# First attention of a two-block model as a deeper tile pipeline, with its affine part in ScalarE's copies and the Newton steps on VectorE

## What was changed

The pipeline starts one step earlier and each engine's order in a step is new: rows are normalised up to three tiles ahead. ScalarE normalises the rows (scale and shift from new small tiles), writes the values to their blocks and applies the affine parameters of queries and keys, one column per partition, while it copies the turned values out of PSUM. All Newton rounds run on VectorE in three operations each; the scaling by the root is on GpSimd. Queries and keys are turned without padding to 32 rows, main and second keys of a head pair lie side by side, so that a scores matmul has 128 columns. The values matmul gives the output already turned. The bias of the values is folded into the output bias by one matmul at the start. Row maxima and shifts take both banks in one operation. The lines of the old order that fall away are in the functions above and are left out of the diff. The loads are put in a new order with the biases as rows, and the feed-forward part waits for the chunks of its first two weights alone at its start.

```diff
+        A_FIRST, A_LAST = -2, NT + 1
+        NEWTON = 3
+        LN_N = 1 + 3 + 3 * NEWTON
+        def chunks(i):
+            return [i] if 0 <= i < NT - 1 else [NT - 1, NT] if i == NT - 1 else [W0_CHUNKS - 1] if i == NT else []
+        def first_guess(dve, base, half, total, y, tmp):
+            dve.tensor_scalar(half, total, 0.5 / HD0, 0.5 * QK_EPS, ALU.mult, ALU.add).then_inc(ln_steps, 1)
+            dve.wait_ge(ln_steps, base + 1)
+            dve.tensor_scalar(y.bitcast(U32), half.bitcast(U32), 1, None, ALU.logical_shift_right).then_inc(ln_steps, 1)
+            dve.wait_ge(ln_steps, base + 2)
+            dve.tensor_scalar(y.bitcast(U32), y.bitcast(U32), -1.0, RSQRT_MAGIC_HALF, ALU.mult, ALU.add).then_inc(ln_steps, 1)
+            dve.wait_ge(ln_steps, base + 3)
+            for n in range(3, 3 + 3 * NEWTON, 3):
+                if n > 3:
+                    dve.wait_ge(ln_steps, base + n)
+                dve.tensor_tensor(tmp, y, y, ALU.mult).then_inc(ln_steps, 1)
+                dve.wait_ge(ln_steps, base + n + 1)
+                dve.scalar_tensor_tensor(tmp, tmp, -1.0, half, ALU.mult, ALU.mult).then_inc(ln_steps, 1)
+                dve.wait_ge(ln_steps, base + n + 2)
+                dve.scalar_tensor_tensor(y, tmp, 1.5, y, ALU.add, ALU.mult).then_inc(ln_steps, 1)
...
 # GpSimd
+            def rounded(c):
+                part = slice(c * W_CHUNK, (c + 1) * W_CHUNK)
+                pool.wait_ge(w0_steps, 2 * c + 1)
+                pool.tensor_tensor(w0[:, part], w0_raw[:, part], rnd[:, c % 2, :], ALU.subtract).then_inc(w0_steps, 1)
             def step(i, k):
-                par, nxt = k % 2, (k + 1) % 2
                 t = i + 1
                 if live(t, NT):
+                    pool.wait_ge(ln_steps, LN_N * (t + 1))
+                    after(pool, t_done, t)
+                    pool.tensor_tensor(qk_norm[:, :, :], qk_cent[:, t % 2, :, :],
+                                       qk_rstd[:, t % 2, :].unsqueeze(2).to_broadcast([P, 2 * H, HD0]), ALU.mult).then_inc(scaled, 1)
+                for c in chunks(i):
+                    pool.wait_ge(magic_steps, 2 * c + 2)
+                    part = slice(c * W_CHUNK, (c + 1) * W_CHUNK)
+                    pool.tensor_tensor(w0_raw[:, part], w0_raw[:, part], rnd[:, c % 2, :], ALU.add).then_inc(w0_steps, 1)
+                    if c != chunks(i)[-1]:
+                        rounded(c)
+                t = i
+                if live(t, NT):
+                    pool.wait_ge(inv_ready, t + 1)
+                    for seg, (lo, hi) in enumerate(((0, MAIN), (MAIN, S))):
+                        pool.tensor_tensor(prob[:, t % 2, :, lo:hi], prob[:, t % 2, :, lo:hi],
+                                           sinv[:, t % 2, seg, :].unsqueeze(2).to_broadcast([P, H, hi - lo]), ALU.mult).then_inc(prob_ready, 1)
+                for c in chunks(i)[-1:]:
+                    rounded(c)
+                if live(t, NT):
+                    if t == 0:
+                        pool.wait_ge(bo_ready, 1)
                     pool.wait_ge(xhat_ready, t + 1)
                     pool.tensor_tensor(x_sb[:, t, :], x_sb[:, t, :], bo_bc[:, :], ALU.add).then_inc(x_biased, 1)
...
+                if -1 <= i < NG - 2:
+                    roots(pool, 0, GT * (i + 2))
                 if i in (7, 11, 15):
...
 # VectorE
             def step(i, k):
...
+                t = i + 1
+                if live(t, NT):
+                    dve.wait_ge(sq_ready, t + 1)
+                    after(dve, scaled, t - 1)
+                    dve.tensor_reduce(qk_mean[:, :], qk_sq[:, :, :], AX.X, ALU.add).then_inc(ln_steps, 1)
+                    dve.wait_ge(ln_steps, LN_N * t + 1)
+                    first_guess(dve, LN_N * t + 1, qk_half[:, t % 2, :], qk_mean[:, :], qk_rstd[:, t % 2, :], qk_tmp[:, t % 2, :])
+                t = i
+                both = banks[:, 5 * 512:7 * 512].rearrange("p (h s) -> p h s", s=S)
+                if live(t, NT):
+                    dve.wait_ge(s_group, GRP * (t + 1))
+                    after(dve, shifted, 2 * t)
+                    for seg, (lo, hi) in enumerate(((0, MAIN), (MAIN, S))):
+                        dve.tensor_reduce(smax[:, seg, :], both[:, :, lo:hi], AX.X, ALU.max).then_inc(max_ready, 1)
+                    dve.wait_ge(max_ready, 2 * (t + 1))
                     after(dve, pt_done, t - 1)
...
+                    for seg, (lo, hi) in enumerate(((0, MAIN), (MAIN, S))):
+                        dve.tensor_tensor(prob[:, t % 2, :, lo:hi], both[:, :, lo:hi],
+                                          smax[:, seg, :].unsqueeze(2).to_broadcast([P, H, hi - lo]), ALU.subtract).then_inc(shifted, 1)
+                for c in chunks(i):
                     if c == 0:
                         dve.wait_ge(w0_in, 3 * 16)
                     after(dve, w0_steps, 2 * (c - 1))
-                    e4m3_magic(dve, magic_steps, 2 * c, w0_raw[:, bass.ds(c * W_CHUNK, W_CHUNK)], rnd[:, par, :])
-                if live(t, NT):
+                    e4m3_magic(dve, magic_steps, 2 * c, w0_raw[:, c * W_CHUNK:(c + 1) * W_CHUNK], rnd[:, c % 2, :])
+                if i == 0:
+                    dve.wait_ge(bo_done, 1)
+                    dve.wait_ge(bo_in, 16)
+                    dve.tensor_tensor(bo_bc[:, :], bank[4][:, 0:D], bo_bc[:, :], ALU.add).then_inc(bo_ready, 1)
+                if live(t, NT):
+                    dve.wait_ge(exp_ready, t + 1)
+                    dve.tensor_reduce(ssum[:, 0, :], prob[:, t % 2, :, 0:MAIN], AX.X, ALU.add).then_inc(sum_ready, 1)
+                    dve.tensor_reduce(ssum[:, 1, :], prob[:, t % 2, :, MAIN:S], AX.X, ALU.add).then_inc(sum_ready, 1)
                     dve.wait_ge(sum_ready, 2 * t + 2)
                     after(dve, prob_ready, 2 * (t - 1))
...
+                    dve.reciprocal(sinv[:, t % 2, :, :], ssum[:, :, :]).then_inc(inv_ready, 1)
+                t = i + 2
+                if live(t, NT):
                     dve.wait_ge(qk_done, t + 1)
-                    after(dve, scaled, t)
-                    after(dve, sq_ready, t)
-                    dve.tensor_tensor(qk_cent[:, :, :].rearrange("p h d -> p (h d)"), bank[1][:, :],
+                    after(dve, scaled, t - 1)
+                    after(dve, sq_ready, t - 1)
+                    dve.tensor_tensor(qk_cent[:, t % 2, :, :].rearrange("p h d -> p (h d)"), bank[1][:, :],
                                       bqk[:, :, :].rearrange("p s n -> p (s n)"), ALU.add).then_inc(cent_ready, 1)
...
+                if i == -1:
+                    dve.wait_ge(cols_ready, 1)
+                    dve.tensor_tensor(bvT[:, :, :], cols[:, :, BV_ROW:BV_ROW + 1].to_broadcast([P, KD, P]),
+                                      cols[:, :, BV_ROW + 1:BV_ROW + 2].to_broadcast([P, KD, P]), ALU.add).then_inc(bv_ready, 1)
+                if -1 <= i < NG - 2:
                     dve.wait_ge(x_in, 16)
-                    for r in range(GT * (i + 1), GT * (i + 2)):
+                    for r in range(GT * (i + 2), GT * (i + 3)):
                         dve.bn_stats(row_bn[:, r, :], x_sb[:, r, :]).then_inc(row_steps, 1)
-                    moments(dve, 0, GT * (i + 1), GT)
-                t = i - 2
+                    moments(dve, 0, GT * (i + 2), GT)
+                t = i - 1
                 if live(t, NT):
                     dve.wait_ge(y_done, t + 1)
                     dve.wait_ge(x_biased, t + 1)
-                    dve.tensor_tensor(x_sb[:, t, :], bank[7][:, 0:D], x_sb[:, t, :], ALU.add).then_inc(x_updated, 1)
+                    dve.tensor_tensor(x_sb[:, t, :], bank[7][:, D:2 * D], x_sb[:, t, :], ALU.add).then_inc(x_updated, 1)
                     dve.wait_ge(x_updated, t + 1)
                     dve.bn_stats(row_bn[:, t, :], x_sb[:, t, :]).then_inc(row_steps, 1)
                     moments(dve, 1, t, 1)
...
+                if i == NT - 1:
+                    for r in range(GT):
+                        normal(r, f_xhat, f_xhat_ready, fT_done)
+                    for n in range(2):
+                        lo_of(n, bank[n], fT_hi, fT_lo)
             run_steps(A_FIRST, A_LAST, step)
...
 # ScalarE
+            def normalised(t):
+                after(act, xT_done, t - 1)
+                act.wait_ge(row_negated, 2 * rooted(0, t))
+                act.activation(a_xhat[:, t % 2, :], x_sb[:, t, :], ACT.Identity, scale=row_rstd[:, t, :], bias=row_neg[:, t, :]).then_inc(xhat_ready, 1)
+            normalised(0)
             act.wait_ge(zeros, 3)
             def hi_of(n, source, turned, done):
...
                 act.activation(xT_hi[:, :, cols].rearrange("p k (a n) -> p a k n", a=2), source[:, :].rearrange("p (a k n) -> p a k n", a=2, k=KD), ACT.Copy).then_inc(done, 1)
             def step(i, k):
-                par, nxt = k % 2, (k + 1) % 2
-                t = i + 1
+                t = i - 1
+                if live(t, NT):
+                    act.wait_ge(pt_done, t + 1)
+                    after(act, o_done, t)
```

(176 more changed lines are left out.)

318 lines of the change are left out of this document (68 added, 250 removed).

## What the kernel has to compute

```python
def _ln(t, w, b):
    m = jnp.mean(t, axis=-1, keepdims=True)
    v = jnp.var(t, axis=-1, keepdims=True)
    return (t - m) * jax.lax.rsqrt(v + EPS) * w + b
...
kv_dca = (y_dca @ Wkv_dca + bkv_dca).reshape(b, DCA, 2, H, HD)
k_dca = _ln(kv_dca[:, :, 0], kn_dca_w, kn_dca_b)
v_dca = kv_dca[:, :, 1]
q = _ln((x @ Wq + bq).reshape(b, s1, H, HD), qn_w, qn_b)
...
k = _ln(kv[..., :HD], kn_w, kn_b)
v = kv[..., HD:]
ctx = _attn(qT, k.transpose(0, 2, 1, 3), v.transpose(0, 2, 1, 3))
ctx_dca = _attn(qT, k_dca.transpose(0, 2, 1, 3), v_dca.transpose(0, 2, 1, 3))
ctx = ctx + DCA_WEIGHT * ctx_dca
return ctx @ Wo + bo
...
x = x + _L0_xattn_ref(_layernorm(x, axis=-1), ctx_1024, ...)
```

## The kernel as it stood

| what | before |
|---|---|
| time, median of 3 runs | 821.16 us (820.94 to 822.77) |
| profiled execution: its time, its span | 826.99 us, 825.2 us |
| busy share of the span: TensorE, VectorE, ScalarE, GpSimd | 88%, 73%, 56%, 59% |
| first attention, first row maxima to the last tile's | 39.90 to 234.75 us |
| first matmul of the feed-forward part | 254.26 us |
| one step, TensorE: turned probabilities, rows and context, values of keys, output, queries and keys, turned output, turned queries and keys, output weights, scores | 1.1, 0.65, 1.9, 1.85, 2.2, 0.4, 1.1, 1.0, 1.7 us |
| one step, VectorE: sums of probabilities, reciprocal, rounding, maxima, shift; small operations of a chain start every | 1.4, 0.3, 1.15, 1.65, 1.4 us; 0.21 us |
| one step, ScalarE: copy of the turned probabilities, exponential, output copy | 1.1, 1.15, 0.4 us |
| one step, GpSimd: twelve Newton operations, affine, product with the reciprocals, rounding, bias | 2.9 busy (3.9 with gaps), 2.9, 2.1, 1.45, 0.7 us |

### Its profile

The page is one execution under the profiler, slowest core; times in us unless marked ns, Lnnn a source line. Parts: engine busy times, 40 slices in busy tenths (PEclk is TensorE's granted clock), DMA queues, the critical chain, the costliest instruction groups (busy, mean ns, idle before and its releaser), DMA issues.

```text
span 825.2 us, 17495 instructions
## 1 busy us (share of the span) xinstructions
PE 726.9 (88%) x6256; PEld 595.1 (72%) x6256; DVE 605.6 (73%) x1407; ACT 461.3 (56%) x930; POOL 483.6 (59%) x752
## 2 busy tenths in 40 slices
PE   1688888888888999999999999999999999976774
PEld 1477677777777888778888888888888888764332
DVE  2689998997853688776776766766776766746997
ACT  0134443443415556776666666666666666647894
POOL 2587878878644777355565666666666664445300
PEclk9779999997958999999999999999999999999998
DMA  7400000013003100000000000000000000000001
GB/s 190 126 6 8 4 8 5 8 48 114 2 1 116 52 27 8 14 1 14 27 21 21 14 20 21 20 27 8 22 25 8 21 2 1 2 2 1 25 27 51
DMA packets 28231, 23.05 MB, mean 28 GB/s; under 512 B 7217, under 2 KB 26609, under 8 KB 28017
## 3 DMA queue, kind: packets, MB, share of 16 engines
q1 hardware_dynamic: 25712, 21.52, 8.5%
q10 hardware_dynamic: 2432, 0.42, 0.3%
HBM read 19.83 MB, written 2.10 MB: 27 GB/s over the span
## 4 chain that ended last, share of the span: by engine, by line
PE 61%; DVE 22%; issue 6%; POOL 5%; ACT 4%; DMA 1%; SPq 0%; DVEq 0%; ACTq 0%; POOLq 0%
PE banks L1546 11%; PE banks L1262 6%; PE banks L1264 5%; PE banks L1263 5%; PE banks L1625 4%; PE banks L1599 4%; PE banks L1591 4%; PE banks L1555 3%; PE banks L1423 3%; PE banks L1424 3%; PE banks L1402 3%; DVE a_xhat L720 2%; DVE h_sum L1026 2%; DVE hid L1029 2%; PE banks L1577 1%
## 5 line engine op out<-in xcount | busy, mean ns | idle before, releaser
L667 POOL TENSOR_TENSOR rstd<-var,minus_half 128x8 f32<-128x8 f32 x65 | 107.7, 1656 | 5.1
L643 POOL TENSOR_TENSOR pr<-pr,rstd 128x256 f32<-128x256 f32 x64 | 39.2, 613 | 80.1 <-DVE pr L976 80.1
L658 POOL TENSOR_TENSOR p_n<-pr,pinv 128x256 f32<-128x256 f32 x64 | 39.3, 613 | 79.5 <-DVE pinv L937 79.5
L1546 PE MATMUL banks<-m_hi,z_hi 128*128 128x256 f32 x256 | 74.5, 291 | 7.5 <-DVE z_lo L929 7.4
L1187 ACT ACTIVATE kT<-banks,gk_q 128x512 f32<-128x512 f32 x64 | 44.0, 688 | 51.5 <-PE banks L1555 51.5
L1546 PE MATMUL banks<-m_hi,z_lo 128*128 128x256 f32 x256 | 72.3, 283 | 0.0
L1546 PE MATMUL banks<-m_lo,z_hi 128*128 128x256 f32 x256 | 72.2, 282 | 0.0
L929 DVE TENSOR_TENSOR z_lo<-banks,z_hi 128x512 fp32r<-128x512 f32 x64 | 43.9, 686 | 31.0 <-ACT z_hi L1153 31.0
L972 DVE TENSOR_REDUCE pmax<-banks 128x4 f32<-128x256 f32 x64 | 27.0, 422 | 48.0 <-PE banks L1591 48.0
L956 DVE TENSOR_REDUCE sums<-q_sq 128x4 f32<-128x512 f32 x64 | 43.7, 683 | 25.2 <-ACT q_sq L1168 25.2
L1546 PEld LDWEIGHTS banks<-m_hi,z_hi 128*128 128x128 f32 x256 | 48.4, 189 | 17.3 <-DVE z_lo L929 15.7
(11 more groups left out here) (181 smaller groups left out, 2323.7 us busy)
## 6 DMA issues: line engine op xcount, KB each, us to landing
w_raw<-in_L_xattn_Wq SPq DMA_DIRECT2D x4, 512.0 KB, 7.1
wo_raw<-in_L_xattn_Wo SPq DMA_DIRECT2D x1, 2048.0 KB, 8.4
k_ctx<-in_ctx SPq DMA_DIRECT2D x16, 128.0 KB, 2.8
w_raw<-in_L_ffn_w_gating SPq DMA_DIRECT2D x16, 128.0 KB, 2.3
out_x<-x_sb SPq DMA_DIRECT2D x4, 512.0 KB, 3.0
x_sb<-in_x SPq DMA_DIRECT2D x1, 1536.0 KB, 12.2
a_ctx<-in_ctx SPq DMA_DIRECT2D x16, 64.0 KB, 1.8
w_raw<-in_L_xattn_Wk SPq DMA_DIRECT2D x2, 512.0 KB, 9.9
```

Source lines behind the costliest of these rows:

```text
L643: pool.tensor_tensor(pr[:, 1 - par, :, :], pr[:, 1 - par, :, :], rstd1[:, par, HC:2 * HC].unsqueeze(2).to_broadcast([P, HC, S]), ALU.mult) ...
L658: pool.tensor_tensor(p_n[:, 1 - par, :, :], pr[:, 1 - par, :, :], pinv[:, 1 - par, :].unsqueeze(2).to_broadcast([P, HC, S]), ALU.mult).the ...
L667: pool.tensor_tensor(rstd1[:, par, :], var1[:, :], minus_half[:, :].to_broadcast([P, 2 * HC]), ALU.pow).then_inc(root1, 1)
L1546: last = nc.tensor.matmul(bank[6][:, za * D:(za + 1) * D], z[:, odd, c, :], mm[:, h, :], start=w % NS == 0 and c == 0 and m == 0, stop=w % ...
```

## Measured

Change in run time: -4.1%.

| what | before | after |
|---|---|---|
| time, median of 4 runs | 821.50 us | 787.06 us (786.78 to 789.45) |
| ratio of after to before, 95% interval | | 0.9585 (0.9563 to 0.9607) |
| profiled execution: its time, its span | 826.99, 825.2 us | 789.45, 787.7 us |
| first maxima to the last tile's, 15 steps | 194.85 us, 12.99 each | 166.72 us, 11.11 each |
| last tile's maxima to the feed-forward part | 19.51 us | 17.32 us |

The kernel is 34.4 us faster. In the profiled executions (which lie 5.5 and 2.4 us above their medians, so that their parts add up to some 3 us more) the first maxima come 6.4 us earlier, the 15 steps take 28.1 us less, the end 2.2 us less, and the later stages are the same.

What follows compares the result with a forecast made beforehand. It took VectorE to bound the old step and a loop through ScalarE's in-order exponential the new, 11.3 us, 11.7 with clock dips; 19 us from steps, 5 start, 2 end: 821 - 26 = 795 us, 8 in 10 between 783 and 806.

Steps and rivals of the forecast that it cites:

- VectorE sets the pace in the kernel before: Attention steps before the change: VectorE, busy 24.18 of 25.00 us, sets the pace, one step every 12.5 us.
- 4.0 us a step leave VectorE, 2 come on, so it needs 10.2: VectorE after the change: rows, scaling and value copies leave, Newton rounds come on; about 10.2 us a step needed.
- 12.5 less 4.0, 0.2 and 0.4, and 2.0 more: VectorE's step: 4.0 us moved off, one guess operation gone, maxima and shifts save 0.4, Newton adds 1.9 to 2.1.
- TensorE's 11.9 and 10.9 us a step: TensorE loses the output turn and half the query and key turns: 11.9 to about 10.9 us a step.
- A loop over the turned probabilities and ScalarE's in-order exponential: Changed step: the exponential waits behind the previous tile's turned output on ScalarE, closing a loop of 11.3 us.
- the values matmuls, put at 1.85 us: Term of the forecast 11.3 us loop: the values product on TensorE, put at 1.85 us.
- The sum: Whole kernel: savings in steps, start and end of 26 us, later stages unchanged, 821 to 795 us.
- 19 us from 15 steps: The 15 steps between first and last row maxima: 1.3 us saved in each, 19 us in all.
- 5 from the start: Kernel start: fewer loads ahead of the first tile save about 5 us.
- 2 from the end: From the last maxima to the second stage, 19.5 us before: about 2 us saved.
- 11.7 had been allowed for clock dips: Changed step: the 11.3 us loop, taken as 11.7 us per step with clock dips.
- longer steps of the kernel before, which the forecast put down to the clock: Steps before the change: 12.99 us each over 15, against 12.5, with the slower clock at both ends.

## Looking back

### Why the prediction was right in its time and wrong in its mechanism

The main cause of the gain: a step of the kernel before was held near 12.5 us by two limits 0.1 to 0.2 us apart, and the change eases both. One was VectorE's own round of work, 12.48 us without a wait. The other was a closed loop of latencies through every engine: sum of squares and guess on VectorE, Newton rounds on GpSimd (beside VectorE's maxima and shift), scaling, affine product and shift on GpSimd, the turn on TensorE, ScalarE's copies, ScalarE's square of the next tile behind them, and the next sum. With the normalising of the rows moved from VectorE to ScalarE in the kernel before, this loop alone was left, 12.3 to 12.4 us long, and the time stayed as it was (822.30 us against 821.50). Two further runs, built on that one, show that the loop then sets the step: with the square put ahead of the copies, and no work taken away, it took 811.07 us (ratio to the kernel before 0.9905, 0.9872 to 0.9937), and with the affine product left out on GpSimd, 1.41 us a step, 802.38 us (0.9783, 0.9764 to 0.9802). After the change VectorE's own round sets the step again, at 11.1 us. Whether those two edits would gain anything with the rows still on VectorE was not run.

- **VectorE sets the pace in the kernel before, being busy 24.18 of 25.00 us, so what leaves it shortens the step.** This is the step that failed. In the trace VectorE indeed had no wait in the steady steps, but it was not the only limit. Moving the rows off it, 1.67 us of every 12.5 us step, gave a ratio of 1.0006 (0.9992 to 1.0019); VectorE then stood idle for 1.4 us ahead of each sum, waiting for the square. Nor was all of its busy time work: the operation on the rows takes 0.40 us when GpSimd is idle, and 1.67 beside GpSimd's product of probabilities and reciprocals. The Trainium skill, "Perfetto Trace Analysis", section "Identifying the Most-Contended Engine", says that the engine with the highest occupancy is the most contended one and is to be optimised first; here 1.67 us a step taken from the engine with 97% changed nothing, and the measurement decides.
- **4.0 us a step leave VectorE, 2 come on, so it needs 10.2.** By its own terms (12.5 less 4.0, 0.2 and 0.4, and 2.0 more) the sum is nearer 9.9, and VectorE was busy 9.93 us in a step of the changed kernel. The terms are less sound than the total, as some durations were mostly waiting: the normalising of the rows, put back on VectorE in the changed kernel, took 1.24 us there, the guess operations behind it became 0.9 us shorter in return, and the step grew by 0.26 us. The time was 789.18 us against 787.06, and the intervals of the two ratios overlap. TensorE's 11.9 and 10.9 us a step were added up from rows that overlap; by the windows it was busy about 10.7 us before and 8.0 after.
- **A loop over the turned probabilities and ScalarE's in-order exponential, 11.3 us, sets the new step.** It does not: the exponential starts when VectorE's shift ends, after ScalarE has been idle for 1.1 to 2.1 us, and with the eight transposes of that loop done twice, 1.1 us more, the kernel took 788.19 us. One term was mis-sized too: the values matmuls, put at 1.85 us, take 0.65 in the changed kernel.
- **What the new step is.** VectorE goes through its list once per step, busy for 9.93 us, with one wait of 0.6 us for the exponential; the rest of the 11.11 us are short gaps between its operations. Nine Newton operations of 0.19 us, one every 0.22 us, are in this list. With them back on GpSimd the kernel took 777.78 us, 9.3 less, and the step fell to some 10.1 us. So this part of the change costs time in the changed kernel; the others earn more than the whole. In that run the chain from sum over Newton, scaling, turn, copies and square to the next sum binds once more: 10.15 us in the step that was read.
- **The sum.** The forecast had 19 us from 15 steps, 5 from the start and 2 from the end. The profiled executions show 28.1, 6.4 and 2.2. The steps are the mis-sized term: 11.11 us on the average, where 11.7 had been allowed for clock dips, against 12.99. Of the 28.1 us, 20.5 are the difference of the steady steps (15 times 12.48 less 11.11). The other 7.6 are longer steps of the kernel before, which the forecast put down to the clock. As an estimate, 1.9 of them are two steps in which GpSimd works out the roots of the updated rows: with the rows on ScalarE, at a clock of 1.00, such steps were 0.9 to 1.0 us longer than their neighbours. Another 2.1 are one step, 14.57 us from maxima to maxima, in which TensorE was busy for 14.26 us, in part at a lowered clock. The rest, some 3.6 us, most of it in the first two steps, was not told apart. In the changed kernel neither the roots nor a mean clock of 0.84 changed the step of 11.1 us. The new step was forecast at 11.3 for another reason than the one that makes it 11.1; the closeness of the two is chance.
- **The start.** The first maxima come 6.4 us earlier in the trace, 33.53 against 39.90 us. From the first tile's centred queries and keys to its maxima it is 12.5 us where it was 17.6, with no affine on GpSimd and 2.0 us of Newton in place of 3.8 in the first tile's chain; the other 1.3 us lie ahead of it. No run was made on this.
- **What stays open.** Which part of the change opened the loop most, the affine in ScalarE's copies, the unpadded turn (4 transposes in 0.6 us where 8 took 1.1), or the shorter Newton time, was not told apart in the changed kernel. That the affine product alone is worth some 18 us was measured in the kernel before with its rows on ScalarE.

### What to carry to other kernels

A pipeline with a fixed order on each engine can be paced by a closed loop through several engines, even where one of them looks full: follow the chain of waits for one full step until it comes back to the operation it started from, and add up the pieces; their sum is the step. Where two limits lie close together, easing one may show nothing until the other is eased too. Before an engine with a high busy share is called the limit, move one of its operations away and see whether the time moves; if an idle gap opens instead, the wait behind that gap names the loop. Then what counts is where work lies on the loop and in what order an engine serves it: one square moved ahead of two copies was worth some 8 us, and 1.7 us a step taken from the busiest engine nothing. An engine that is off the loop can also slow down and cost nothing, as TensorE did in the changed kernel at a mean clock of 0.84. And before a longer step is put down to the clock, see whether an engine has more work in it.

### What the runs showed of the hardware

Some operations of VectorE on SBUF data were held while GpSimd worked. The guess operations on 32 columns take 0.18 us when GpSimd is idle; in the changed kernel's steady step they took (VectorE and GpSimd in its timeline):

```profile
88.36 0.69 DVE L385 TENSOR_SCALAR qk_half<-qk_mean 128x32 f32<-128x32 f32 x1
89.08 0.66 DVE L387 TENSOR_SCALAR qk_rstd<-qk_half 128x32 uint32<-128x32 uint32 x1
89.77 0.18 DVE L389 TENSOR_SCALAR qk_rstd<-qk_rstd 128x32 uint32<-128x32 uint32 x1
```

```profile
88.28 0.73 POOL L575 TENSOR_TENSOR w<-w_raw,rnd 128x256 fp32r<-128x256 f32 x1
88.97 0.73 POOL L606 TENSOR_TENSOR x_sb<-x_sb,bo_bc 128x256 f32<-128x256 f32 x1
```

Each of the first two ends some 0.04 us after the GpSimd operation beside it (89.01 and 89.70 us), and the third, with GpSimd idle, takes 0.18. All of these are TENSOR_SCALAR operations. Not every operation was held: beside GpSimd's product the addition of the biases to queries and keys, which reads PSUM, took 0.63 us, and the sum of squares, which reads and writes SBUF, 0.67 us, where it took 0.69 with GpSimd idle. The Trainium skill, "VectorE: DVE Perf Modes", section "Two Vector instructions with no wait between them", tells of a second SBUF read interface, shared with GpSimd, that an operation in a two-port mode reads through; the rows above agree with a shared interface. That the guess operations run in such a mode no run here shows. So a duration in a row can be mostly waiting: the same normalising of rows took 1.67 us in the kernel before, 1.24 when put back into the changed kernel, and 0.40 at the start of the kernel before, with no GpSimd work beside it.
